# Row maxima of an attention kernel: two key blocks per VectorE instruction, from the two 64-row halves of TensorE

### Which function is being tuned?

```python
x = x + attn_a(layernorm(x))      # linear attention and an MLP
x = x + ffn(layernorm(x))
x = x + attn_b(layernorm(x))      # the block below
x = x + ffn(layernorm(x))

def attn_b(x):
    q, k, v = split_heads(x @ W_w.T + W_b)
    attn = softmax(q @ k.T * DH ** -0.5)
    return (attn @ v) @ out_w.T + out_b
```

### What was edited?

The scores for the maxima use the high parts of q and k alone: one matmul in rows 0 to 63 of the array for key block kb, and one in rows 64 to 127 for kb + 1, into both side banks. One VectorE instruction reduces the 1024 columns, so 64 maxima per head become 32 pairs. Three ticks hold four pairs, from the head's tick 4 on, in fixed slots: 0 (before the scores), 1 (between them), 2 (after them), 3 (amid the products with V). Projections go one to a tick, ticks 0 to 3. The weight split moves to GpSimd, tick 8 of the head before. The two differences that VectorE takes move from ticks 2 and 29 to 28 and 30.

```diff
-MAX_FROM = 5
-SIDE = 3
+MAX_FROM = 4
+MAX_PAIRS = 32
+SPLIT_AT = 8
-LOW_DVE = (2, 29)
+LOW_DVE = (28, 30)
+PAIR_SLOTS = ((0, 3), (2,), (1,))
 def aux_jobs(p, last):
...
+            jobs.append((2, ("turn", b)))
...
+            jobs.append((2, ("out", b)))
+    if not (last and p >= HEAD):
+        if v < 4:
+            jobs.append((1, ("proj", parity, v)))
+        if v >= MAX_FROM:
+            n = sum(len(PAIR_SLOTS[u % 3]) for u in range(v - MAX_FROM))
+            for k, slot in enumerate(PAIR_SLOTS[(v - MAX_FROM) % 3]):
+                if n + k < MAX_PAIRS:
+                    jobs.append((slot, ("max", parity, n + k)))
...
+def job_banks(job):
+    if job[0] == "max":
+        return (6, 7)
+    return {"proj": (6 + job[-1] % 2,), "turn": (6,), "out": (7,), "shift": (7,)}[job[0]]
...
                 if kind == "max":
                     t, kb = max_operands(job[2])
-                    return pe.matmul(out, q1[i][:, t * P:(t + 1) * P], k1[i][:, cols(kb)], start=True, stop=True)
+                    pe.matmul(out, q1[i][0:DH, t * P:(t + 1) * P], k1[i][0:DH, cols(kb)], start=True, stop=True)
+                    return pe.matmul(ps[:, banks[1], :], q1[i][DH:P, t * P:(t + 1) * P], k2[i][DH:P, cols(kb + 1)],
+                                     start=True, stop=True)
...
+                        if job[0] == "out":
+                            if job[1] == 0:
+                                pe.wait_ge(wo_in, g * 32 + 32)
+                            pe.wait_ge(aux_used, m - turn_back(p, k, last))
+                        pe.wait_ge(aux_used, m - used_before(p, k, last, first))
+                        aux(job, job_banks(job)).then_inc(aux_done, 1)
...
-                        if job[0] == "max" and job[2] == 16 * half:
-                            pe.wait_ge(spread_lo[half], (n + 1) * 16 + 16)
+                            if job[0] == "max" and job[2] == 8 * half:
+                                pe.wait_ge(spread_hi, (n + 1) * 96 + half * 48 + 48)
...
-                    ins = nc.vector.tensor_reduce(maxes[:, t, kb:kb + 1], src, AX, ALU.max).then_inc(aux_used, 1)
+                    both = ps[:, banks[0]:banks[0] + 2, :].rearrange("p b n -> p (b n)")
+                    nc.vector.tensor_reduce(maxes[:, t, kb // 2:kb // 2 + 1], both, AX, ALU.max).then_inc(aux_used, 1)
...
-                if p % HEAD == HEAD - 1 and not last:
-                    split_wkq(p // HEAD % 2, g * 32 + 64)
...
+            def split_wkq(g, p):
+                nc.gpsimd.tensor_copy(wkq_hi[:], wkq[:]).then_inc(wkq_half, 1)
+                pool.wait_ge(wkq_half, g * 2 + p // HEAD + 1)
+                nc.gpsimd.tensor_tensor(wkq_lo[:], wkq[:], f32(wkq_hi[:]), ALU.subtract).then_inc(wkq_ready, 1)
```

More of the change, by code:

```diff
@@ L68, in aux_jobs @@
         if p % PAIR == (HEAD + 8 * b + 12) % PAIR:
-            jobs.append(("turn", b))
+            jobs.append((2, ("turn", b)))
         if p % PAIR == (HEAD + 8 * b + 13) % PAIR:
[L71 to L82, removed]
-def max_operands(n):
-    return (n // 2, n % 2) if n < 16 else (8 + (n - 16) // 2, n % 2) if n < 32 else ((n - 32) // 2, 2 + n % 2)
+            jobs.append((2, ("out", b)))
[7 more added lines that the diff above has]
+                    jobs.append((slot, ("max", parity, n + k)))
+        if v == SHIFT_AT:
+            jobs.append((1, ("shift", parity)))
+    return sorted(jobs, key=lambda job: job[0])
+def max_operands(n):
+    return (n, 0) if n < 16 else (n - 16, 2)
+def job_banks(job):
+    if job[0] == "max":
+        return (6, 7)
+    return {"proj": (6 + job[-1] % 2,), "turn": (6,), "out": (7,), "shift": (7,)}[job[0]]
 def low_on_dve(p, last):
@@ L115, in block_program, with pair_banks @@
         o_ps = ps[:, 4:6, :]
-        def aux_bank(m, first=False):
-            return 4 + m % 4 if first else 6 + m % 2
+        def pair_banks(n):
+            return (4 + 2 * (n % 2), 5 + 2 * (n % 2))
         xT = sb("xT_sb", [P, T])
@@ L146, in block_program @@
         p_lo = sb("p_lo", [P, RING, 2 * BLK], F16)
-        maxes = sb("maxes", [P, NT, NB])
+        maxes = sb("maxes", [P, NT, NB // 2])
         row_max = sb("row_max", [P, NT])
@@ L238, in block_program @@
         w_in = [sem(f"w_in{i}") for i in range(2)]
-        wkq_ready = sem("wkq_ready")
+        wkq_ready, wkq_half = sem("wkq_ready"), sem("wkq_half")
         v_in = [sem(f"v_in{i}") for i in range(2)]
@@ L256, in first_jobs, with tick_jobs @@
         def first_jobs(p):
-            return [j for j in aux_jobs(p, False) if j[0] in ("proj", "max", "shift")]
+            return [j for j in aux_jobs(p, False) if j[1][0] in ("proj", "max", "shift")]
+        def tick_jobs(p, last, first):
+            return first_jobs(p) if first else aux_jobs(p, last)
         PROLOGUE = [j for p in range(ROT) for j in first_jobs(p)]
-        AUX_FIRST = NB + 4 * NT + 1
-        assert AUX_PAIR % 2 == 0
+        AUX_FIRST = NB + MAX_PAIRS + 1
         def aux_before(p, last, first=False):
@@ L268, in aux_before, with used_before, turn_back @@
             return AUX_FIRST + len(PROLOGUE) + sum(len(aux_jobs(q, last)) for q in range(ROT, p))
+        def used_before(p, k, last, first):
+            banks = set(job_banks(tick_jobs(p, last, first)[k][1]))
+            earlier = [j for q in range(p) for j in first_jobs(q)] if first else [
+                j for q in range(p - PAIR // 2, p) for j in aux_jobs(q + PAIR, last and q >= ROT)]
+            earlier = [j for _, j in earlier + tick_jobs(p, last, first)[:k]]
+            for back, job in enumerate(reversed(earlier)):
+                if banks & set(job_banks(job)):
+                    return back
+            return len(earlier)
+        def turn_back(p, k, last):
+            earlier = [j for _, j in aux_jobs(p - 1 + PAIR, last and p - 1 >= ROT)
+                       + aux_jobs(p, last)[:k]]
+            return list(reversed(earlier)).index(("turn", aux_jobs(p, last)[k][1][1]))
         def low_count(p, last, dve):
@@ L349, in pair_moves @@
                     return
+                load_w(1, g * 2 + 3)
                 for half in range(2):
                     spread(0, g * 2 + 2, half)
-                load_w(1, g * 2 + 3)
                 sp.wait_ge(pv_done, g * PAIR + HEAD)
@@ L491, in _, with aux @@
             layernorm(2, lambda b: (x_new, NB + max(b + 1, 3)))
-            def aux(job, bank):
-                out = ps[:, bank, :]
+            def aux(job, banks):
+                out = ps[:, banks[0], :]
                 kind, i = job[0], job[1]
@@ L520, in scores, with times_v @@
                     last.then_inc(scores_done, 1)
-            def times_v(p):
+            def times_v(p, kt):
                 i, v = p // HEAD % 2, p % HEAD
[L525 to L535, removed]
+                k = 2 * (v % 8) + kt
+                for t in range(4):
+                    at0 = (t % 2) * VW
+                    w = slice(kt * BLK + t * P, kt * BLK + (t + 1) * P)
+                    pe.matmul(o_ps[:, t // 2, at0:at0 + VW], p_hi[:, p % RING, w], v_head[i][:, k, :],
+                              start=(k == 0 and t % 2 == 0), stop=False, skip_group_check=True)
+                    last = pe.matmul(o_ps[:, t // 2, at0:at0 + DH + 1], p_lo[:, p % RING, w],
+                                     v_head[i][:, k, 0:DH + 1], start=False, stop=(k == NT - 1),
+                                     skip_group_check=True)
+                if kt == 1:
+                    last.then_inc(pv_done, 1)
             pe.wait_ge(normed, 3 * NB)
@@ L541, in _ @@
                 pe.wait_ge(xn_lo_done, NB + b + 1)
-                aux(("proj", 0, b), aux_bank(b, True)).then_inc(aux_done, 1)
+                aux(("proj", 0, b), (4 + b,)).then_inc(aux_done, 1)
             def first_max(n):
                 if n == 0:
[L546 to L552, removed]
+                    pe.wait_ge(spread_hi, 48)
+                if n == 8:
+                    pe.wait_ge(spread_hi, 96)
+                pe.wait_ge(aux_used, NB + max(n - 1, 0))
+                aux(("max", 0, n), pair_banks(n)).then_inc(aux_done, 1)
+            AHEAD, WITH = 7, 2
             for i in range(2 * NT):
@@ L559, in _ @@
                 n = WITH * (i - AHEAD)
-                for k in range(max(n, 0), min(n + WITH, 4 * NT)):
+                for k in range(max(n, 0), min(n + WITH, MAX_PAIRS)):
                     first_max(k)
-                if n - WITH < 4 * NT <= n:
+                if n - WITH < MAX_PAIRS <= n:
                     pe.wait_ge(neg_max_ready, 1)
-                    aux(("shift", 0), aux_bank(NB + 4 * NT, True)).then_inc(aux_done, 1)
+                    aux(("shift", 0), (6,)).then_inc(aux_done, 1)
             def tick(g, p, last, first=False):
@@ L569, in tick @@
                 n = g * 2 + p // HEAD
-                jobs = first_jobs(p) if first else aux_jobs(p, last)
+                jobs = tick_jobs(p, last, first)
                 done = aux_before(p, last, first)
[L573 to L579, removed]
```

(61 more changed lines are left out.)

### Where does the old version spend its time?

One profiled execution on the slowest core, in us unless ns is written; L12 is line 12 of the kernel. 1 busy time (PEld: TensorE's weight loads), 2 busy tenths in 40 slices (PEclk: granted clock), 3 DMA queues, 4 the chain that ended last, 5 costly groups with the idle time before them and its releaser, 6 DMA issues.

```text
span 1619.7 us, 33955 instructions
## 1 busy us (share of the span) xinstructions
PE 1447.6 (89%) x12250; PEld 1081.7 (67%) x12250; DVE 1172.8 (72%) x1651; ACT 1112.4 (69%) x1260; POOL 1135.5 (70%) x561
## 2 busy tenths in 40 slices
PE   6797989899999898998899898989998989989988
PEld 2453567677767676776677676767676767777745
DVE  5746977786868686877777777858686868776533
ACT  1244678676777777777777686767777777768954
POOL 2345578686867677877777786768777768778755
PEclk9899999999999999999999999999999999999989
DMA  3002030202020201102020202020202011010000
GB/s 88 1 1 54 1 82 2 68 1 72 1 68 1 71 2 34 35 22 51 2 68 1 71 2 68 1 71 1 68 1 65 8 27 42 21 48 16 2 0 26
DMA packets 25195, 51.33 MB, mean 32 GB/s; under 512 B 6832, under 2 KB 13232, under 8 KB 25008
## 3 DMA queue, kind: packets, MB, share of 16 engines
q1 hardware_dynamic: 22640, 47.56, 11.5%
q10 hardware_dynamic: 2368, 1.32, 0.3%
HBM read 5.67 MB, written 1.05 MB: 4 GB/s over the span
## 4 chain that ended last, share of the span: by engine, by line
PE 62%; DVE 14%; issue 10%; DMA 6%; ACT 4%; POOL 2%; SPq 1%; DVEq 0%; ACTq 0%; POOLq 0%
PE ps L503 15%; PE ps L530 10%; PE ps L517 10%; PE ps L518 10%; PE ps L532 5%; DVE maxes L919 4%; DMA k<-k 3%; ACT p L721 3%; DMA k<-q 2%; DVE o_sb L969 2%; PE ps L404 2%; PE ps L406 2%; PE ps L405 2%; PE ps L510 2%; DVE wkq_hi L891 1%
## 5 line engine op out<-in xcount | busy, mean ns | idle before, releaser
L1069 POOL TENSOR_TENSOR p_lo<-p,p_hi 128x1024 f16<-128x1024 f32 x472 | 1017.0, 2165 | 335.8 <-ACT p_hi L730 333.7
L919 DVE TENSOR_REDUCE maxes<-ps 128x1 f32<-128x512 f32 x1024 | 698.1, 690 | 154.9 <-PE ps L503 153.5
L721 ACT ACTIVATE p<-ps 128x1024 f32<-128x1024 f32 x512 | 533.4, 1042 | 338.5 <-PE ps L518 338.4
L730 ACT ACTIVATE p_hi<-ps 128x1024 f16<-128x1024 f32 x512 | 531.8, 1039 | 0.0
L503 PE MATMUL ps<-k,q 128*128 128x512 f32 x1024 | 436.0, 430 | 83.6 <-DVE maxes L919 49.4
L530 PEld LDWEIGHTS ps<-v_head,p_hi 128*128 128x128 f16 x4096 | 362.7, 98 | 133.1 <-issue 117.8
L530 PE MATMUL ps<-v_head,p_hi 128*128 128x129 f16 x4096 | 436.9, 223 | 4.7 <-POOL p_lo L1069 2.3
L517 PE MATMUL ps<-q,k 128*128 128x512 f32 x1024 | 426.5, 416 | 2.6 <-ACT p L709 1.9
L532 PE MATMUL ps<-v_head,p_lo 128*128 128x65 f16 x4096 | 418.3, 194 | 0.0
L518 PE MATMUL ps<-q,k 128*128 128x512 f32 x1024 | 407.5, 398 | 0.0
L532 PEld LDWEIGHTS ps<-v_head,p_lo 128*128 128x128 f16 x4096 | 367.8, 99 | 8.5 <-issue 8.0
(11 more groups left out here) (128 smaller groups left out, 1004.4 us busy)
## 6 DMA issues: line engine op xcount, KB each, us to landing
q<-k SPq DMA_DIRECT2D x64, 256.0 KB, 3.8
v_head<-v_all SPq DMA_DIRECT2D x16, 516.0 KB, 3.4
k<-k SPq DMA_DIRECT2D x32, 256.0 KB, 4.5
k<-q SPq DMA_DIRECT2D x32, 256.0 KB, 3.0
xT_sb<-in_xT SPq DMA_DIRECT2D x4, 256.0 KB, 7.0
wkq<-in_wkq SPq DMA_DIRECT2D x16, 64.0 KB, 2.3
out_xT<-xT_sb SPq DMA_DIRECT2D x4, 256.0 KB, 2.4
v_all<-in_wgu SPq DMA_DIRECT2D x2, 384.0 KB, 5.9
```

The costliest lines, as they stand in the source:

```text
L721: nc.scalar.activation(p32[:, p % RING, :], src, ACT.Exp, scale=DH ** -0.5)
L730: nc.scalar.activation(p_hi[:, p % RING, :], src, ACT.Exp, scale=DH ** -0.5).then_inc(hi_done, 1)
L919: ins = nc.vector.tensor_reduce(maxes[:, t, kb:kb + 1], src, AX, ALU.max).then_inc(aux_used, 1)
L1069: nc.gpsimd.tensor_tensor(p_lo[:, p % RING, :], p32[:, p % RING, :], p_hi[:, p % RING, :], ALU.subtract).then_inc(lo_pool, 1)
```

### How long did it take before?

| What | Value |
|---|---|
| Time, median of 3 runs | 1625.12 us (1620.24 to 1628.9) |
| Profiled execution, span | 1619.7 us |
| TensorE matmuls busy | 1447.6 us, 89% |
| VectorE busy | 1172.8 us, 72% |
| ScalarE busy | 1112.4 us, 69% |
| GpSimd busy | 1135.5 us, 70% |
| Chain that ended last | TensorE 62%, VectorE 14%, issue 10%, DMA 6%, ScalarE 4%, GpSimd 2% |

### Did it help?

New time over old: 1.0987, so slower.

The changed kernel takes 1784.51 us (1778.67 to 1791.22) against 1625.72 us before (median of four runs): a ratio of 1.0987, with a 95% interval of 1.0951 to 1.1023. It is slower by 159 us. The profiled execution spans 1782.3 us, with a mean granted TensorE clock of 0.93 against 0.967 before.

The account below looks back on a forecast made before the run. TensorE was taken to set the pace before (2.40 us a tick with maxima), alternating with VectorE's reductions after. Rounds +26, queue about +30, weight split -31 and copies -50 us gave net -25: 1600 us, range 1535 to 1685.

Parts of the forecast that it names:

- An end slower than before: Whole kernel: chance 0.32 of ending slower, against 0.55 for faster and 0.13 for within half a per cent.
- One round: Row maxima: a pair's matmuls, reduction and handover take 1.85 us; four rounds 7.4 us against 7.2 before, +26 us.
- The fixed cost of a reduction: VectorE's reductions for the maxima: about 0.16 us of 0.69 is fixed, so one twice as long takes 1.22 us.
- the term for transposes, output products and the division: Side banks: transposes and output products join the queue, as does the division of 2.17 us: about +30 us.
- The weight split: Before the projections: the split leaves VectorE and happens 24 ticks early, -31 us.
- the key and query copies: Copies laying out keys and queries: some 80 us of the chain, 50 gone as maxima skip waiting for the last copy.
- The rival: Pair rounds: halves do not overlap or handover is dearer; round 2.05 us, 102 us more, some 1700 us; slower 0.32.

### Why was the prediction wrong?

The main cause: after the change one pair of row maxima holds both side banks of PSUM, so each thing that keeps VectorE from reducing that pair stops TensorE, and with it the pipeline. Two things do so. First, the addition and the division that finish a query block wait on VectorE until GpSimd's subtraction has ended: they took 1.43 + 2.23 us in one block, and 0.40 + 0.84 in another. An addition that began while GpSimd was at work took 1.64 us in the mean, any other 0.40, and the change raised the number of the first kind from 18 to 48 of 64. With both replaced by one-input instructions of some 0.4 us, which did not wait although GpSimd was at work, the changed kernel fell by 142 us (to 1642.28) and the kernel before by about 70 (to 1555.18); 72 of the 159 us are this. Second, transposes and output products need the same banks: left out as well, they gave back another 92 us in the changed kernel and 16 in the kernel before, another 76 us. In the changed kernel with the division replaced, TensorE's matmuls stood 31 us for these banks, before such a job until a pair had been reduced, or before a pair until such a job had been read; in the kernel before with the same edit none did. With both out the two kernels stand 11 us apart (1550.2 against 1538.88 us).

Point by point:

- The direction was wrong: 1600 us was forecast, within 1535 to 1685, and 1784.51 was measured. An end slower than before had been given a chance of 0.32, but for another reason (the last point).
- One round, a pair's matmuls and its reduction, was put at 1.85 us, four rounds at 7.4 us against 7.2 before, 26 us in all. That was right: four rounds took 7.45 us in the trace, three ticks with maxima alone 7.48 us against 7.23. The fixed cost of a reduction in that sum, 0.16 us, stands in no row that the prediction shows; the changed kernel bears it out (2 x 690 - 1223 = 157 ns).
- The step that failed is the term for transposes, output products and the division, put at about 30 us. It was counted as a short queue of jobs at a fixed length. The two causes above measured 72 + 76 = 148 us. The division's 2.17 us had been read off the trace of the kernel before, but as the length of that instruction; it is mostly a wait (0.43 us without one), and the addition in front of it, which took 0.40 us there, came into the same wait (mean 468 ns before, 1328 ns after). In the kernel before, where a block ends amid the maxima, a one-block reduction stood between addition and division; now they can follow each other directly.
- What the trace adds to the queue is the clock. In one such place TensorE stood 3.67 us for a reduction; in the 6 us behind it the granted clock was 0.50, that is 1.2 GHz, and score matmuls came every 0.43 us, where 0.23 is usual (634.29 to 634.52 us):

```profile
1114.28 1.12 PE L530 MATMUL ps<-consts,o_sb 128*128 128x128 f32 x4 [3.67 <-DVE maxes L944]
...
1118.37 0.63 PE L539 MATMUL ps<-q,k 128*128 128x512 f32 x1
1118.80 0.63 PE L540 MATMUL ps<-q,k 128*128 128x512 f32 x1
...
1119.54 1.02 ACT L745 ACTIVATE p<-ps 128x1024 f32<-128x1024 f32 x1 [6.88 <-PE ps L540]
...
1114.00:1117.00 3.00, 2.72 (x22) 2.43 (x22) 0.97 (x2) 0.00 (x0) 1.07 (x1) 0.50 0.00 0
1117.00:1120.00 3.00, 3.00 (x7) 1.82 (x6) 1.23 (x1) 0.46 (x1) 0.00 (x0) 0.50 0.00 0
```

  (Timeline of all engines, then the windows view, whose seventh number is the granted clock, of the changed kernel.) Over the whole span the granted clock stood at 0.50 for 249 us, against 106 in the kernel before and 109 in the changed kernel with the division replaced, whose mean is 0.967 again. So the loss of clock came with the waits, and is part of the 142 us.
- The weight split was to give 31 us. The kernel before with that alone took 1589.23 us, 34 less than the 1623.35 us beside it: right.
- Of the 80 us that the key and query copies hold on the chain, 50 were to go. The trace does not show them gone: TensorE's maxima waited 22.5 us for copies before and still 19.2 us after. The DMA share of the chain did fall, from 6% to 1%, but with the division replaced it is 4% again, so other waits had taken much of its place. Lines of TensorE's maxima (idle before them, us and times, matmuls and weight loads together), the kernel before and then the changed kernel:

```profile
DMA k<-q: 22.5, 15
...
DVE maxes L944: 200.2, 284
...
DMA k<-k: 19.2, 16
```

- The rival, that the array's two halves do not run together, was to make a round take 2.05 us. That did not come about: the two matmuls of a pair start 0.01 us apart or less, and four rounds took 7.45 us, or 1.86 each. Yet the halves bring TensorE little: a pair holds it 0.44 us to the next matmul, and a single block in a stream 0.24. The rival's time, some 1700 us, was nearer than the forecast, but by luck.

The Trainium skill has the rule that bears on the main cause. Its page "SBUF — State Buffer", section "Who interferes with whom", says that a VectorE instruction with two inputs in SBUF contends with a GpSimd instruction that reads SBUF, that the one that comes second waits until the first is done, and that one with at most one SBUF input, outside VectorE's two-port modes, does not contend. The traces agree: 1.43 and 2.23 us for the two-input instructions, 0.42 and 0.45 us for one-input reciprocals, both while GpSimd was at work.

What stays open: with the transposes and output products of three blocks moved to ticks without maxima, and the division as it is, the changed kernel took 1795.09 us, no less than without that edit; why they cost as much there was only read from the ticks, not tried further. The 72 and 76 us hold in the order in which the two were taken out; the transposes left out with the division kept was not run. Nor was it tried what part of the 76 us the number of jobs has: in the kernel before a transpose takes the place of one of a tick's three maxima, and now it comes on top of the pairs. Of the 142 us, the share of the lower clock was not taken apart. The control's 16 us are a net figure, since in it the last tick of a pair of heads grew from 2.34 to 4.95 us. How the last 11 us come together (34 us of gain, and losses in rounds and in the later projections) was not taken apart.

### What carries over to other kernels?

Before two results are put into one wider instruction, ask what the wider buffer does to the slack: here a pair filled the whole ring, and every wait of the consumer, much of which had been hidden, came through to the engine that sets the pace. When an instruction's time in a trace varies fivefold for one shape (0.40 to 2.3 us here), suspect a wait, and find what it waits for before the time is used in a sum, since a change of order shifts how often the wait is met. And test a suspected wait by an instruction of the same length that does not need the contested path: this told the waiting from the work, with the same edit in the kernel before as the control.

### What did the runs show of the hardware?

- Two matmuls in the two 64-row halves start together (0.01 us apart at most), but a pair saves TensorE little here. From its start to the next matmul's a pair takes 0.42 to 0.44 us in nearly every place at the full clock. A single 128-row block of the kernel before took 0.31 us behind products with V (from 701.34 to the next score matmul at 701.65 us), and 0.24 between score matmuls: 0.44 against 0.48 to 0.55 for two. Timeline of TensorE, changed kernel, then the kernel before:

```profile
701.97 0.50 PE L523 MATMUL ps<-k,q 64*128 64x512 f32 x1
701.98 0.50 PE L524 MATMUL ps<-k,q 64*128 64x512 f32 x1
702.41 0.23 PE L551 MATMUL ps<-v_head,p_hi 128*128 128x129 f16 x1
...
702.11 0.40 PE L503 MATMUL ps<-k,q 128*128 128x512 f32 x1
702.35 0.39 PE L517 MATMUL ps<-q,k 128*128 128x512 f32 x1
```

- One VectorE reduction of 1024 columns over two PSUM banks takes 1223 ns, and two of 512 take 2 x 690 = 1380: the wide instruction saves 157 ns, less than the 0.6 us for which VectorE then waits for TensorE in each round.
- The weight split takes 0.75 us on GpSimd (0.29 + 0.46). On VectorE it took 0.51 us with GpSimd idle (0.22 + 0.29, at 717 us) and 4.26 us with GpSimd at work (2.15 + 2.11, at 629 us): there, too, the time was a wait.
